# Turning probabilities and x by DMA, and taking weight sums earlier, in an attention and feed-forward kernel

## What was changed

- Probabilities: tiles 2 to 13 go by DMA, where it was 2, 3, 12 and 13. The halves get other places in memory.
- x: tiles 3 to 15 go by DMA. ScalarE and VectorE split xn from SBUF where they split the turned x from PSUM.
- Sums: the eight gate units are loaded into memory that G's making has freed, and summed on ScalarE while V is made. The sixteen out and val units are summed in the first batch of tiles, through two pairs of buffers. Tiles 4 to 11 have no sums.
- Orders: six buffers of the turned Wo become ten places, and its first two turns come earlier in G's stage; one transpose of the second key pair goes ahead of the keys; six more transposes run at the start; the bias parts move by a tile.

```diff
 MATS = (GATE, OUT, VAL)
-TURNED = (2, 3, 12, 13)
+TURNED = tuple(range(2, NT - 2))
+BOTH = (0, 1, 3, 5, 7)
+OTHER = (2, 4, 6)
...
         W_sb = raf[:, 4096:8192].rearrange("p (h n) -> p h n", h=H)
-        woT = [raf[:, i:i + 512] for i in (0, 512, 8192, 8704, 1024, 1536)]
+        woT = [raf[:, i:i + 512] for i in 2 * (8192, 8704, 0, 512, 1024, 1536) + (0, 512, 8192, 8704)]
...
         probT = raf[:, 2048:4096].bitcast(F16).rearrange("p (s t j n) -> p s t j n", s=2, t=2, j=NJ)
-        parts = raf[:, 6144:8192].bitcast(F16).rearrange("p (s k n) -> p s k n", s=2, k=2)
+        early = raf[:, 2048:4096].rearrange("p (s n) -> p s n", s=2)
         unit_s = raf[:, 4096:6144].rearrange("p (s n) -> p s n", s=2)
...
         xn = raf[:, 10752:11264]
+        x_parts = raf[:, 8192:8704].bitcast(F16).rearrange("p (k n) -> p k n", k=2)
         x_first = [raf[:, 9216:9728], raf[:, 10240:10752]]
...
         l_xf = [sem(f"l_xf{i}") for i in range(2)]
+        l_ue = [sem(f"l_ue{i}") for i in range(2)]
         l_us = [sem(f"l_us{i}") for i in range(2)]
...
         u_sum, u_gsum, u_gam = sem("u_sum"), sem("u_gsum"), sem("u_gam")
+        l_xn = sem("l_xn")
         u_clip, u_round, u_tern = sem("u_clip"), sem("u_round"), sem("u_tern")
...
-            if t < TB - 1:
-                return parts[:, t % 2]
-            return GA[:, 1, 0:2, 0, :] if t < TB else GA[:, 1, 2 * (t % 2):2 * (t % 2) + 2, 2, :]
+            if t == 2:
+                return ternary.bitcast(F16)
+            if t < 6:
+                return GA[:, 1, 2 - 2 * (t % 2):4 - 2 * (t % 2), 0, :]
+            if t < 8:
+                return VA[:, 0, t % 2, 0:4, :].rearrange("p (k j) n -> p k (j n)", k=2)
+            return GA[:, 1, 2 * (t % 2):2 * (t % 2) + 2, t // TB - 1, :]
...
                 sp.dma_start(x_first[t], x_t[0][:, t]).then_inc(l_xf[t], 16)
+            def load_unit(dst, m, i, s, q, landed):
+
+                if m == OUT:
+                    sp.dma_start(dst[:, i, :], ow_u[2 * q + s, i]).then_inc(landed[i], 16)
+                else:
+                    sp.dma_start(dst[:, i, :].rearrange("p (a d) -> p a d", a=2),
+                                 (gw_u, vw_u)[m][4 * q + (2 * s + i)]).then_inc(landed[i], 16)
+
+            sp.wait_ge(g_done, 2 * H)
+            for n in range(NU):
+                if n >= 2:
+                    sp.wait_ge(u_sum, n - 1)
+                load_unit(early, GATE, n % 2, n // 2 % 2, n // 4, l_ue)
             sp.wait_ge(woT_done, H)
...
-            def load_unit(dst, m, i, s, q, landed):
-
-                if m == OUT:
-                    sp.dma_start(dst[:, i, :], ow_u[2 * q + s, i]).then_inc(landed[i], 16)
-                else:
-                    sp.dma_start(dst[:, i, :].rearrange("p (a d) -> p a d", a=2),
-                                 (gw_u, vw_u)[m][4 * q + (2 * s + i)]).then_inc(landed[i], 16)
-
             def turn_unit(m, i, s, q):
...
-            def load_sums(t):
+            def load_sums(g):
                 for i in range(2):
-                    if t:
-                        sp.wait_ge(u_sum, 2 * t + i - 1)
-                    load_unit(unit_s, MATS[t // TB], i, t % 2, t % TB // 2, l_us)
+                    if g in BOTH and g:
+                        sp.wait_ge(u_sum, NU + 2 * BOTH[BOTH.index(g) - 1] + i + 1)
+                    elif g in OTHER:
+                        sp.wait_ge(v_done, 2 * NJ)
+                        if g > 2:
+                            sp.wait_ge(u_sum, NU + 2 * g - 4 + i + 1)
+                    n = 2 * g + i
+                    if g in BOTH:
+                        load_unit(unit_s, MATS[1 + n // NU], i, g % 2, g % 4 // 2, l_us)
+                    else:
+                        load_unit(unit_p, MATS[1 + n // NU], i, g % 2, g % 4 // 2, l_up)
...
+                for read in {6: (5,), 7: (4,), 8: (6, 7), 14: (10,), 15: (11,)}.get(t, ()):
+                    sp.wait_ge(l_p[read % 2], 32 * turned_count(read))
                 turn_unit(MATS[t // TB - 1], i, t % 2, t % TB // 2)
+
+            def turn_x(t):
+
+                sp.wait_ge(a_xTl, t + 1)
+                sp.wait_ge(a_sc, 2 * t - 2)
+                sp.dma_start_transpose(out=xnT[:, t % 2].rearrange("p t m n -> p (t m) n"),
+                                       in_=x_parts.rearrange("p k n -> p (k n)")).then_inc(l_xn, 16)
...
             for t in range(NT):
+                if 0 < t < TB:
+                    load_sums(2 * t - 1)
+                if t == TB:
+                    load_sums(NU - 1)
                 if t >= TB:
...
                         else:
-                            sp.wait_ge(l_p[i], 32 * turned_count(TB - 2 - i))
+                            sp.wait_ge(u_sum, NU + 2 * OTHER[-1] + i + 1)
                         load_unit(unit_p, MATS[t // TB - 1], i, t % 2, t % TB // 2, l_up)
...
                             turn_terns(t - 1, i)
-                if t + 1 < NM * TB:
-                    load_sums(t + 1)
+                if 3 <= t + 1 < NT:
+                    turn_x(t + 1)
                 if t - 1 in TURNED:
                     turn_parts(t - 1)
+                if 0 < t < TB:
+                    load_sums(2 * t)
                 if t == NM * TB - 1:
...
                 if h >= 6:
-                    act.wait_ge(v_done, (h - 6) // 2 * 2 + 2)
-                act.activation(woT[h % 6], B45[h % 2][:, :], ACT.Copy).then_inc(woT_copied, 1)
+                    act.wait_ge(v_done, (h - 6) // 2 * 2 + (4 if h in (12, 13) else 2))
+                act.activation(woT[h], B45[h % 2][:, :], ACT.Copy).then_inc(woT_copied, 1)
...
                                    accum_out=mx_wo[:, k:k + 1]).then_inc(s_wo, 1)
-                if n == 2 * H - 3:
+                if n == 3:
                     wo_copy(0)
...
                                scale=scl[:, 1:2]).then_inc(v_high, 1)
+
+            def unit_sum(unit, landed, count, m, k):
+
+                act.wait_ge(landed, 16 * count)
+                act.activation(unit, unit, ACT.Abs, accum_out=wsum[:, m, k:k + 1]).then_inc(u_sum, 1)
+
+            def sums(g):
+
+                for i in range(2):
+                    n = 2 * g + i
+                    unit, landed, order = (unit_s, l_us, BOTH) if g in BOTH else (unit_p, l_up, OTHER)
+                    unit_sum(unit[:, i, :], landed[i], order.index(g) + 1, MATS[1 + n // NU], n % NU)
...
                     x_high(j // 2, j // 2)
+                for n in ((0,), (1,), (2,), (3,), (4, 5), (6, 7))[j]:
+                    unit_sum(early[:, n % 2, :], l_ue[n % 2], n // 2 + 1, GATE, n)
...
                     act.wait_ge(a_prob, t + 1)
-                    if t == 2 and 0 in TURNED:
-                        act.wait_ge(l_p[s], 32)
+                    if t - 2 in TURNED:
+                        act.wait_ge(l_p[s], 32 * turned_count(t - 2))
+                    if t == 6:
+                        act.wait_ge(a_pv, TB)
                     act.activation(prob_parts(t)[:, 0, :], prob[:, s, :], ACT.Copy).then_inc(a_pTh, 2)
...
-            def unit_sum(t, m, i, k):
-
-                act.wait_ge(l_us[i], 16 * (t + 1))
-                act.activation(unit_s[:, i, :], unit_s[:, i, :], ACT.Abs, accum_out=wsum[:, m, k:k + 1]).then_inc(u_sum, 1)
-
             def tern(t, i):
...
                 act.wait_ge(u_round, n + 1)
+                if t == TB and i == 0:
+                    act.wait_ge(l_p[0], 32)
                 if t > TB:
...
                 act.wait_ge(a_nm, t - 1)
-                act.wait_ge(a_xT, t)
+                act.wait_ge(a_xTl, t)
                 act.activation(xn, XA[:, t, :], ACT.Identity, bias=nm[:, s, :], scale=rs[:, s, :]).then_inc(a_xn, 1)
+
+            def x_part(t):
+
+                act.wait_ge(a_xn, t + 1)
+                if t > 3:
+                    act.wait_ge(l_xn, 16 * (t - 3))
+                act.activation(x_parts[:, 0, :], xn, ACT.Copy).then_inc(a_xTh, 1)
...
-            def sums(t, s):
-
-                for i in range(2):
-                    unit_sum(t, MATS[t // TB], i, 4 * (t % TB // 2) + 2 * s + i)
-
             def attend(t, s):
-                if 0 < t < NT - 1:
-                    x_high(t + 1, 1 - s)
+                if t == 1:
+                    x_high(2, 0)
                 if t == 1:
                     v_high_part(NJ - 1, 1)
-                if t and t < NM * TB:
-                    sums(t, s)
+                if 2 <= t <= TB:
+                    sums((2, 4, NU - 1)[t - 2])
                 if t:
...
                     normal(t + 2, s)
+                    if t:
+                        x_part(t + 2)
                 if t == NT - 1:
                     x_integers(0, 0, 0)
-                if t == 0:
-                    sums(0, 0)
+                    bias_part(1)
+                if t < TB:
+                    sums((0, 1, 3, 5)[t])
+                if t == TB - 1:
+                    sums(6)
                 if t >= TB:
...
                     tern(t, 1)
-                if NT - 3 <= t < NT - 1:
```

(47 more changed lines are left out.)

## The computation

```python
x = x + tanh(g_xattn[0]) * xattn(layernorm(x), ctx_512, Wq, w_kc_q, w_kc_kv, W_qr, W_kr, Wo)
x = x + tanh(g_ffn[0]) * ffn(layernorm(x), gate_w, gate_b, val_w, val_b, out_w, out_b)

# xattn, with its weights folded by the kernel into G (scores = xn @ G) and V (out = probabilities @ V)
scores = einsum('bhsr,bhlr->bhsl', q_r, k_r)
attn = softmax(scores, axis=-1)

# each bit_linear of ffn
gamma_w = clip(mean(abs(w)), 1e-05, None)
w_dq = clip(round(w / gamma_w), -1.0, 1.0) * gamma_w
x_dq = clip(round(x * scale_x), -128.0, 127.0) / scale_x
gate = silu(bit_linear(x, gate_w, gate_b)); val = bit_linear(x, val_w, val_b)
return bit_linear(gate * val, out_w, out_b)
```

## Where the time went without the edit

| | us |
|---|---|
| Time before, median of 3 runs (lowest, highest) | 488.96 (488.47, 489.87) |
| Profiled execution, its own time | 489.67 |
| Its span | 487.9 |
| PE (TensorE matmul) busy | 470.4 (96%) |
| DVE (VectorE) busy | 379.7 (78%) |
| ACT (ScalarE) busy | 301.8 (62%) |
| POOL (GpSimd) busy | 123.8 (25%) |

### Its profile

One profiled execution on the slowest core, in us unless ns is written; L12 is line 12 of the kernel. 1 busy time (PEld: TensorE's weight loads), 2 busy tenths in 40 slices (PEclk: granted clock), 3 DMA queues, 4 the chain that ended last, 5 costly groups with the idle time before them and its releaser, 6 DMA issues.

```text
span 487.9 us, 7210 instructions
## 1 busy us (share of the span) xinstructions
PE 470.4 (96%) x2404; PEld 235.1 (48%) x2404; DVE 379.7 (78%) x730; ACT 301.8 (62%) x429; POOL 123.8 (25%) x183
## 2 busy tenths in 40 slices
PE   6997999999899999999999999999999999999996
PEld 4775884443354555555554444444444444444442
DVE  1378777666767877877787697999999889888783
ACT  2664997664755888888866584455455554455440
POOL 0000000002222222222233133323544443433610
PEclk9999999999999999999999999999999999999999
DMA  8996000038527998889959594044344334443423
GB/s 257 337 393 285 1 1 0 1 121 310 173 94 229 226 276 217 254 146 283 177 130 171 132 176 89 15 79 79 79 97 89 82 78 89 92 96 80 101 65 108
DMA packets 106653, 69.59 MB, mean 143 GB/s; under 512 B 82432, under 2 KB 89088, under 8 KB 106112
## 3 DMA queue, kind: packets, MB, share of 16 engines
q1 hardware_dynamic: 105792, 68.90, 54.8%
q10 hardware_dynamic: 832, 0.33, 0.3%
HBM read 45.61 MB, written 4.19 MB: 102 GB/s over the span
## 4 chain that ended last, share of the span: by engine, by line
PE 81%; DVE 8%; DMA 5%; ACT 4%; issue 2%; ACTq 0%; SPq 0%; POOL 0%; DVEq 0%
PE B L954 23%; PE B L893 13%; PE B L865 12%; PE B L976 11%; PE B L810 5%; PE B L841 4%; DMA RA<-L_ffn_gate_w 4%; PE B L946 2%; PE B L879 2%; PE B L795 1%; PE B L826 1%; PE B L756 1%; PE B L749 1%; PE B L737 1%; DMA VA<-rope_cos 1%
## 5 line engine op out<-in xcount | busy, mean ns | idle before, releaser
L954 PE MATMUL B<-GA,RA 128*128 128x512 bf16 x512 | 116.2, 380 | 0.0
L865 PE MATMUL B<-GA,RA 128*128 128x512 f16 x384 | 88.0, 379 | 2.3 <-DVE RA L1215 2.3
L893 PE MATMUL B<-VA,RA 128*128 128x512 f16 x384 | 85.3, 379 | 0.2 <-DVE RA L1130 0.2
L954 PEld LDWEIGHTS B<-GA,RA 128*128 128x128 bf16 x512 | 47.5, 98 | 59.9 <-issue 7.3
L686 ACT ACTIVATE GA<-B,unscale 128x512 f32<-128x512 f32 x64 | 43.2, 686 | 35.7 <-PE B L954 31.0
L976 PE MATMUL B<-VA 128*128 128x512 bf16 x256 | 59.8, 379 | 1.0 <-DVE XA L1330 1.0
L865 PEld LDWEIGHTS B<-GA,RA 128*128 128x128 f16 x384 | 37.1, 98 | 47.2 <-issue 6.2
L893 PEld LDWEIGHTS B<-VA,RA 128*128 128x128 f16 x384 | 37.5, 98 | 43.5 <-issue 0.7
L1282 DVE SCALAR_TENSOR_TENSOR VA<-B,unscale,GA 128x512 f32<-128x512 f32 x64 | 47.0, 747 | 13.2 <-PE B L954 10.7
L424 POOL TENSOR_TENSOR RA<-RA,rsum 128x1024 f32<-128x1024 f32 x16 | 36.3, 2270 | 74.7 <-DVE rsum L1230 74.7
L976 PEld LDWEIGHTS B<-VA 128*128 128x128 bf16 x256 | 25.0, 98 | 31.5 <-DVE XA L1330 1.5
(11 more groups left out here) (134 smaller groups left out, 700.3 us busy)
## 6 DMA issues: line engine op xcount, KB each, us to landing
RA<-L_ffn_gate_w SPq DMA_DIRECT2D x16, 512.0 KB, 4.4
RA<-L_ffn_out_w SPq DMA_DIRECT2D x16, 512.0 KB, 4.9
RA<-L_ffn_val_w SPq DMA_DIRECT2D x16, 512.0 KB, 5.1
VA<-L_xattn_Wq SPq DMA_DIRECT2D x4, 1024.0 KB, 12.4
XA<-L_xattn_Wo SPq DMA_DIRECT2D x4, 1024.0 KB, 13.9
XA<-x SPq DMA_DIRECT2D x4, 1024.0 KB, 9.8
out<-XA SPq DMA_DIRECT2D x16, 256.0 KB, 2.2
VA<-L_xattn_w_kc_q SPq DMA_DIRECT2D x4, 384.0 KB, 5.7
```

Of the source, the lines that this page charges most:

```text
L865: mm = pe.matmul(B01[:, half, :], xnT[:, s, xp, m, :], GA[:, gp, m, b, 512 * half:512 * half + 512], start=(n == 0), stop=(n == 3 * DM - 1))
L893: mm = pe.matmul(B45[s][:, :], probT[:, s, pp, j, :], VA[:, b, vp, j, :], start=(j == 0 and n == 0), stop=(j == NJ - 1 and n == 2))
L954: mm = pe.matmul(bank, xqT[:, s, m, :], w[:, c // 2, 2 * (c % 2):2 * (c % 2) + 2, :, m, :], start=(first and m == 0), stop=(not first and ...
```

## Expected

TensorE was taken to bound the kernel, never standing still from about 131 to 261 us. From 489.0 us, 12.8 us of turns came off and 3.0 us were given back: 479.2 us, range 475.5 to 485.5.

## Timing with the edit

Run time went up by 1.3%.

The changed kernel takes 495.29 us (median of 6 executions, 493.92 to 499.08) against 489.41 us (median of 6, 488.47 to 490.82): ratio 1.0126, 95% interval 1.0085 to 1.0167. It is slower by some 6 us, where 10 us less were forecast.

What follows compares the result with a forecast made beforehand.

Steps and rivals of the forecast that it cites:

- 12.8 us of transposes off TensorE: Tiles 3 to 15: probability turns of eight tiles (7.0 us) and x turns of thirteen (5.8 us) leave TensorE.
- 3.0 us back: Gain lost again in two places: 1.5 us in the first batch and 1.5 us in tiles 13 to 15.
- TensorE bounded tiles 4 to 12: From about 131 to 261 us TensorE never stands still; a middle tile goes from 11.67 to 10.36 us.
- the 0.87 us forecast for the probability turn: Tiles 4 to 11: each tile's probability turn leaves TensorE, saving 0.87 us a tile, 7.0 us over eight.
- The step that failed: Middle tiles: DMA stays near full, but each transpose has an estimated 6 us between its last half and its reader.
- the 5.8 us counted for them: Tiles 3 to 15: thirteen x turns of 0.45 us leave TensorE, 5.8 us saved.
- The rival that was named: x transposes queue on a nearly full DMA; thirteen tiles wait 1.3 us or more, first batch stalls: about 491 us; slower 0.08.
- Sums in the first batch, 1.5 us allowed: First batch of tiles: ScalarE carries sixteen sums instead of eight, with loads waiting for one another, costing 1.5 us.
- The start, counted as nothing: Ahead of the tiles: the small orders were taken to cost nothing.
- The end, 1.5 us allowed: Tiles 13 to 15: TensorE already stands behind VectorE and ScalarE, so saved turns return only in part, 1.5 us lost.

## Looking back

### Why the prediction was wrong

The prediction took 12.8 us of transposes off TensorE and gave 3.0 us back, for 479.2 us. The measured 495.3 us lies beyond its range (475.5 to 485.5), on the slower side of the kernel before (489.4).

**What was right.** TensorE bounded tiles 4 to 12, and the turns left it. With x turned on TensorE again and the probabilities by DMA, a tile took 10.86 us where it had taken 11.73: the 0.87 us forecast for the probability turn. That part works in these tiles; the mix reads the turned probabilities two tiles after their scores. Of the whole time little of it came through (488.4 us), for the end did not follow, as told below.

**The step that failed** is the one that gave each transpose "an estimated 6 us between its last half and its reader" and so charged the scores no wait for x. The 6 us came from no row, but the room was about that: 6.4 us at tile 10. There the turn was issued 3.1 us after its last half and landed 5.2 us after that, 8.2 us in all, and TensorE stood 1.8 us. The prediction counted the DMA from the moment its data were ready. The x turn is not issued then: SyncE issues it behind the turns of the rounded weight units, and ScalarE rounds them behind the split of the next x, which waits for the last x turn to have read the only buffer. This ring of rounding (4.4 us), load and unit turn issued (2.2), x turn (5.2) and split (0.9) took 12.6 us there and 11.9 us in the mean of five rounds, with no matmul in it, against 10.36 us of matmuls in a tile.

**The main cause of the measured outcome, slower instead of faster, is that ring.** Cutting it at one place, with a second buffer for the split x and every byte still moved, brought the time from 495.3 to 489.0 us, with the DMA share (the busy share of the 16 DMA engines) at 1.04 instead of 0.96. Taking x out of it altogether gave 488.4 us, so even with the ring cut the x turns by DMA brought nothing of the 5.8 us counted for them. Nine more DMA transposes of the same size that nobody waited for raised the DMA share from 0.90 to 1.01 and cost 0.9 us, which is within the noise. What the DMA traffic does is stretch the ring: with half the bytes in the 24 unit loads the x turn landed in 3.3 us instead of 4.7, a tile took 10.44 us, and the kernel 480.5 us. That is 14.8 us, more than the 6.3 us of the cut ring, so the ring explains the slowing and not the whole miss. With the second buffer 489.0 us are still 9.8 above the forecast. By its profiled execution, an estimate puts 6.0 us of that in tiles 4 to 12, where a tile took 11.12 us and not 10.36 with scores still waiting for an x turn issued late, and some 3 us in the first batch; the rest is not assigned.

**The rival that was named**, the x turns late by 1.3 us a tile for 491 us, had the right place and named half of the reason, the traffic. It had a chance of 0.08. Its sum is wrong: 13 x 1.3 us and 1.5 us on top of 479.2 us are 497.6 us, and the measured 495.3 us lies below that. A tile gave back 1.7 us (12.05 instead of 10.36), of which 0.3 are the lower clock, so its 1.3 us was close.

**Sums in the first batch, 1.5 us allowed.** Between the mixes of tiles 2 and 4 the changed kernel took 25.7 us (23.3 before) where 20.7 us of matmuls are; 1.7 of the 5.0 lost are the lower clock, the rest waits. ScalarE stood 2.9 us for a unit to sum, and everything behind it was late. The last pair of the sixteen sums is loaded and taken in tile 4, where the description of the change has none. With these last sums behind the exponentials and the x turn of tile 5 issued ahead of their loads, the wait moved by a tile and the time stayed (490.3 us). What would close that gap is open.

**The start, counted as nothing.** The first mix came 3.07 us later in the profiled execution. ScalarE stood 1.78 us for the last gate unit and VectorE 1.46 us for x, whose loads landed in a median of 13.5 us, before 9.8. In four other executions whose kernels are the same up to there the first mix came at 135.29, 135.97, 136.16 and 137.87 us, 0.2 to 2.8 us late. Most of the spread is the clock: the 24 matmuls of scores ahead of that mix took 5.34, 6.45, 6.09 and 6.85 us there, and 7.03 us in the profiled execution of the changed kernel, where 1.7 of the 3.07 us are this. How much of the rest is cost and how much chance is not settled. (The turned Wo has the same six places as before, in another order, and not ten.)

**The end, 1.5 us allowed.** From the mix of tile 12 to that of tile 15 both kernels took 26.67 us: nothing came back there at all. With x on TensorE that stretch was longer, 30.26 us, and ended only 0.6 us earlier than before although it had begun 4.15 us earlier: the chain of waits was VectorE's and ScalarE's, with no matmul in it. The bias step that the change moved took 2.84 us in it in place of 1.28 us; with the second buffer it took the same and the stretch was 25.59 us, so it is a part at most. Why the stretch is 4.7 us longer with x on TensorE is open.

**The clock, not in the prediction.** Three of TensorE's stops (2.3 and 0.8 us close together, 3.1 us, 2.0 us) were followed in the profiled execution by a granted clock of 0.50 (1.2 of 2.4 GHz) while 24 matmuls of scores ran, 7.04 us for the 24 instead of 5.34: 5.1 us in all three together. The spread of the changed kernel's six times, 493.92 to 499.08 us, goes with the mean clock, 0.996 to 0.988. The execution at 0.996 is still 4.5 us above the kernel before, so the clock is the smaller part of the 5.9 us. The stops came first, two of the three at a late x turn. The Trainium skill, "TensorE: Matmul & The Clock Gate", Part 1, says that the lower rate is the engine's default and that activity lifts it; the trace agrees in that each time the lower level came behind a stop and gave way to the full one under matmuls. The granted clock was still 1.00 in the stop itself (238 to 239 us) and fell, there, one microsecond after the matmuls had begun again.

### What to carry to other kernels

Before a piece of work goes from a busy engine to a DMA, follow one item all the way round: who issues the DMA, what stands ahead of it in that queue, what frees its source, and whether that leads back to the last one. The round's time has to be below the step of the bounding engine, and it is worked out with landing times under the traffic of that place, not with those of a quiet one. A busy share of the DMA engines near 1 says little by itself: here nine added transposes took it from 0.90 to 1.01 at a cost of 0.9 us, and a second buffer of 2 KB a partition was worth 6.3 us.

### What the runs showed of the hardware

- The same DMA transpose (128 x 1024 of 16 bits, 256 KB) was issued by SyncE in 1.23 to 1.34 us when little stood ahead, and in 1.91 to 3.10 us behind a load and a unit turn; from the start of the issue it landed in a median of 3.0 us when it was issued first, 3.3 us with half the load bytes, 4.7 us in the changed kernel. The Trainium skill, "DMA: Bandwidth & Descriptors", Latency and other measured facts, gives 261 GB/s for a DMA transpose with a non-contiguous middle dimension, measured on one kernel; an estimate from it is 1.0 us for 256 KB. Nine such turns that nobody waited for raised the share by 0.11 over 120 us, which is 1.5 us of all 16 engines each; the measurement decides, and the page's rate is not reached here.
- The DMA share is of packet time and is no rate: at 1.05 the engines carried 397 GB/s of plain loads (110 to 118 us of the changed kernel), at 0.96 they carried 202 GB/s with transposes among them (170 to 290 us).
- TensorE's clock fell to 0.50 after two stops close together (2.3 and 0.8 us), after one of 3.1 us and after one of 2.0 us; with the x turn issued first, after stops of 3.7, 2.1 and 2.7 us. Stops of 0.4 to 1.8 us in other tiles and one of 2.5 us ahead of the first batch were not followed by a fall, nor were those of 1.5 and 1.2 us in the kernel before. So a stop can cost a further 1.7 us, and the length of the stop alone does not tell whether it will.
- VectorE's step on 128 x 1024 in f32 (out and one input f32, the other bf16) took 1.28 us alone and 2.84 us in the chain (2.92 us in the timeline) with GpSimd at work on a 128 x 1024 product beside it, in four kernels. No run took GpSimd's product away, so that it is the cause is not shown.
